# Masks at the heads of three chunks added by VectorE, and a new split of the lifts, in a graph attention layer

### What does this kernel compute?

```python
def _L1_gnn_ref(x, adj, W, a):
    Wh = x @ W
    e_src = Wh @ a[:d_out]
    e_dst = Wh @ a[d_out:]
    e = jax.nn.leaky_relu(e_src[:, None] + e_dst[None, :], 0.2)
    mask = (adj > 0) | jnp.eye(N, dtype=bool)
    e = jnp.where(mask, e, -9e15)
    alpha = jax.nn.softmax(e, axis=1)
    return alpha @ Wh
x = _layernorm(x + _L0_gnn_ref(x, L0_gnn_evals, adj, L0_gnn_t), axis=-1)
x = _layernorm(x + _L1_gnn_ref(x, adj, L1_gnn_W, L1_gnn_a), axis=-1)
```

### What does the change do?

Four tiles of chunk 1 and chunk 3 and two of chunk 2, at their heads, no longer get their masks by the accumulating DMA. Their int8 masks are loaded into two small buffers by SyncE's queue; VectorE lifts such a tile into PSUM banks 6 and 7 and adds the mask from there into the score tile. VectorE lifts five (chunk 1) or two (chunks 2 and 3) of its other tiles ahead of these. GpSimd lifts 18, 18 and 11 tiles in the three chunks instead of 16, 16 and 12. In chunk 1 the rows of the chunk before are finished from t = 10 instead of 14; the minima of the next chunk are searched at t = 25 and 26 instead of 27 and 28, the transposes ahead of them and the spreading behind them stand later in PE's list, and ScalarE's copies and row steps are shifted by a few tiles.

```diff
+    HAND_PAIRS = {0: (), 1: (0, 1), 2: (0,), 3: (0, 1)}
     POOL_TILES = {
         0: (27, 29, 31),
-        1: tuple(t for t in range(TILES) if t % 2 == 1),
-        2: tuple(t for t in range(TILES) if t % 2 == 1),
-        3: tuple(t for t in range(TILES) if t % 5 in (2, 4)),
+        1: tuple(t for t in range(4, TILES) if t % 2 == 1 or t in (8, 14, 20, 26)),
+        2: tuple(t for t in range(2, TILES) if t % 2 == 1 or t in (8, 14, 20)),
+        3: tuple(t for t in range(4, TILES) if t % 5 in (2, 4)),
     }
+    VECTOR_AHEAD = {0: 0, 1: 5, 2: 2, 3: 2}
+        hand = [2 * j + i for j in HAND_PAIRS[c] for i in range(2)]
+        VECTOR_ORDER[c] = own_tiles[:ahead] + hand + own_tiles[ahead:]
...
+    HAND_PLACES = (5, 6)
+    HAND_STEPS = {(c - 1, 14 + j): h for h, (c, j) in enumerate(HANDS) if h > 1}
...
+            def load_hand(h):
+                c, j = HANDS[h]
+                if h < len(HAND_PLACES):
+                    sp.wait_ge(nearest_turned, 2)
+                else:
+                    sp.wait_ge(hand_masked, 2 * (h - len(HAND_PLACES) + 1))
+                sp.dma_start(pen_places[HAND_PLACES[h % 2]], mask_dram[j, c, :, :, :]).then_inc(hand_in[h % 2], 16)
...
+            first_add = (1, len(HAND_PAIRS[1]))
...
-                    if c == 0:
+                    if c == 0 or (c, j) == first_add:
                         add_mask(c, j)
...
-                    if c > 0:
+                    if c > 0 and j not in HAND_PAIRS[c] and (c, j) != first_add:
                         add_mask(c, j)
...
             def turn_attended(i):
                 pe.wait_ge(shift_made, 2 + i // 2 + (1 if i // 2 < 3 else 0))
+                pe.wait_ge(hand_masked, 2 * sum(c <= i // 2 + 1 for c, _ in HANDS))
...
-                        if t == 16 and c + 1 < CHUNKS:
+                        if t == (18 if c == 1 else 20) and c + 1 < CHUNKS:
                             pe.wait_ge(rows_taken, 2 * c)
                             turn_nearest(c + 1, c + 2)
-                        if t == 19 and c + 1 < CHUNKS:
+                        if t == 23 and c + 1 < CHUNKS:
                             spread_least(c + 2)
...
-                        if t == 2 and c == JOINED:
+                        if t == (1 if c < JOINED else 2) and c > 1:
                             copy_attended(2 * c - 2)
                             copy_attended(2 * c - 1)
...
+                by_hand = t // 2 in HAND_PAIRS[c]
...
                 nc.vector.scalar_tensor_tensor(
-                    halves(score_tile(t)), halves(slope_src[:, c * CHUNK:(c + 1) * CHUNK]), slope_dst[:, t:t + 1],
+                    ps[:, 6:8, :] if by_hand else halves(score_tile(t)),
+                    halves(slope_src[:, c * CHUNK:(c + 1) * CHUNK]), slope_dst[:, t:t + 1],
                     first_shift if early else shift, ALU.min, ALU.add).then_inc(lifted_vector, 1)
...
+            def add_pen(c, t):
+                h = HANDS.index((c, t // 2))
+                dve.wait_ge(hand_in[h % 2], 16 * (h // 2 + 1))
+                dve.wait_ge(lifted_vector, lifts_by("vector", c, t))
+                nc.vector.scalar_tensor_tensor(halves(score_tile(t)),
+                                               halves(pen_places[HAND_PLACES[h % 2]][:, t % 2, :]),
+                                               1.0, ps[:, 6:8, :], ALU.mult, ALU.add).then_inc(hand_masked, 1)
...
-                    if t not in POOL_TILES[c]:
-                        lift(c, t)
-                    if c == 1 and t == 2:
+                    upto = VECTOR_ORDER[c].index(t) + 1 if t in VECTOR_ORDER[c] else lifted
+                    for tile in VECTOR_ORDER[c][lifted:upto]:
+                        lift(c, tile)
+                        if tile // 2 in HAND_PAIRS[c]:
+                            add_pen(c, tile)
+                    lifted = max(lifted, upto)
+                    if c == 1 and t == 3:
                         scale_first_sum()
                     if c == 1 and t == 6:
                         join_sums()
-                    if t == 14 and c < JOINED:
+                    begin = 10 if c == 1 else 14
+                    if t == begin and c < JOINED:
                         finish = finish_attention(2 * c - 2)
-                    if t == 20 and c < JOINED:
+                    if t == begin + 6 and c < JOINED:
                         finish = finish_attention(2 * c - 1)
...
-                    if c + 1 < CHUNKS and t in (27, 28):
-                        find_least(c + 2, t - 27)
+                    if c + 1 < CHUNKS and t in (25, 26):
+                        find_least(c + 2, t - 25)
```

More of the change, by code:

```diff
@@ L73, in build @@
     JOINED = CHUNKS - 1
+    HAND_PAIRS = {0: (), 1: (0, 1), 2: (0,), 3: (0, 1)}
     POOL_TILES = {
         0: (27, 29, 31),
-        1: tuple(t for t in range(TILES) if t % 2 == 1),
-        2: tuple(t for t in range(TILES) if t % 2 == 1),
-        3: tuple(t for t in range(TILES) if t % 5 in (2, 4)),
-    }
+        1: tuple(t for t in range(4, TILES) if t % 2 == 1 or t in (8, 14, 20, 26)),
+        2: tuple(t for t in range(2, TILES) if t % 2 == 1 or t in (8, 14, 20)),
+        3: tuple(t for t in range(4, TILES) if t % 5 in (2, 4)),
+    }
+    VECTOR_AHEAD = {0: 0, 1: 5, 2: 2, 3: 2}
+    VECTOR_ORDER = {}
+    for c in range(CHUNKS):
+        hand = [2 * j + i for j in HAND_PAIRS[c] for i in range(2)]
+        own_tiles = [t for t in range(TILES) if t not in POOL_TILES[c] and t not in hand]
+        ahead = VECTOR_AHEAD[c]
+        VECTOR_ORDER[c] = own_tiles[:ahead] + hand + own_tiles[ahead:]
     mask_dram = nc.dram_tensor("mask_dram", [PAIRS, CHUNKS, P, 2, CHUNK], int8, kind="Internal").ap()
@@ L151, in lifts_by @@
     def lifts_by(engine, c, t):
-        there = sum(len(POOL_TILES[b]) for b in range(c)) + sum(e <= t for e in POOL_TILES[c])
-        return there if engine == "pool" else c * TILES + t + 1 - there
+        if engine == "pool":
+            return sum(len(POOL_TILES[b]) for b in range(c)) + sum(e <= t for e in POOL_TILES[c])
+        return sum(len(VECTOR_ORDER[b]) for b in range(c)) + VECTOR_ORDER[c].index(t) + 1
     def whole(g, k):
@@ L162, in lows @@
         return sum(not whole(h, i) for h in range(g + 1) for i in range(TILES if h < g else k + 1))
+    HANDS = [(c, j) for c in range(CHUNKS) for j in HAND_PAIRS[c]]
+    HAND_PLACES = (5, 6)
+    HAND_STEPS = {(c - 1, 14 + j): h for h, (c, j) in enumerate(HANDS) if h > 1}
     def taken_after(task):
@@ L347, in build @@
         mask_added = [sem(f"mask_added{j}") for j in range(PAIRS)]
+        hand_in = [sem(f"hand_in{i}") for i in range(len(HAND_PLACES))]
+        hand_masked = sem("hand_masked")
         probs_ready = sem("probs_ready")
@@ L450, in _ @@
                 sp.wait_ge(x1_out[i], 16 * GROUPS // 2)
+            for h in range(2):
+                load_hand(h)
             load_x1(0)
@@ L453, in _ @@
                 for t in range(TILES):
+                    if (c, t) in HAND_STEPS:
+                        load_hand(HAND_STEPS[c, t])
                     if t in LATE_STEPS.get(c, ()):
@@ L527, in add_mask @@
             def add_mask(c, j):
-                pool.wait_ge(lifted_vector, lifts_by("vector", c, 2 * j + 1))
+                for t in (2 * j, 2 * j + 1):
+                    if t not in POOL_TILES[c]:
+                        pool.wait_ge(lifted_vector, lifts_by("vector", c, t))
                 if lifts_by("pool", c, 2 * j + 1) > 0:
@@ L928, in exponent @@
             def exponent(c, t):
-                act.wait_ge(mask_added[t // 2], 16 * (c + 1))
+                if t // 2 in HAND_PAIRS[c]:
+                    act.wait_ge(hand_masked, 2 * HANDS.index((c, t // 2)) + t % 2 + 1)
+                else:
+                    act.wait_ge(mask_added[t // 2], 16 * sum(t // 2 not in HAND_PAIRS[b] for b in range(c + 1)))
                 nc.scalar.activation(score_tile(t), score_tile(t), ACT.Exp, bias=bias_dst[:, t:t + 1], scale=-SCALE)\
@@ L1003, in _ @@
                     if c > 0:
-                        if t == 2 and c == JOINED:
+                        if t == (1 if c < JOINED else 2) and c > 1:
                             copy_attended(2 * c - 2)
                             copy_attended(2 * c - 1)
-                        if t == (15 if c < JOINED else 22):
+                        if t == (17 if c < JOINED else 22):
                             centre(GROUPS + 2 * c - 2)
-                        if t == (16 if c < JOINED else 23):
+                        if t == (18 if c < JOINED else 23):
                             scale_rows(GROUPS + 2 * c - 2)
-                        if t == (21 if c < JOINED else 26):
+                        if t == (23 if c < JOINED else 26):
                             centre(GROUPS + 2 * c - 1)
-                        if t == (22 if c < JOINED else 27):
+                        if t == (24 if c < JOINED else 27):
                             scale_rows(GROUPS + 2 * c - 1)
-                if c == 1:
```

(21 more changed lines are left out.)

### Where does the old version spend its time?

One profiled execution on the slowest core, in us unless ns is written; L12 is line 12 of the kernel. 1 busy time (PEld: TensorE's weight loads), 2 busy tenths in 40 slices (PEclk: granted clock), 3 DMA queues, 4 the chain that ended last, 5 costly groups with the idle time before them and its releaser, 6 DMA issues. The chain is left out here.

```text
span 797.0 us, 10824 instructions
## 1 busy us (share of the span) xinstructions
PE 756.5 (95%) x3358; PEld 518.4 (65%) x3358; DVE 639.9 (80%) x879; ACT 601.1 (75%) x886; POOL 417.4 (52%) x296
## 2 busy tenths in 40 slices
PE   7999999999999999999999999999997598999994
PEld 6788888888888888888877666545443253354441
DVE  5999999998775776789889779899579987989703
ACT  6788888886878787777777757859966777887582
POOL 1000000003676676777877767842965878679901
PEclk9999999999999999999999999999999899999998
DMA  8999999996879898997988995999899999999992
GB/s 340 415 416 416 416 415 417 417 412 252 274 270 321 288 308 283 323 313 265 355 289 309 318 337 164 296 251 263 236 300 268 277 305 299 290 285 287 286 287 86
DMA packets 100516, 246.05 MB, mean 309 GB/s; under 512 B 5842, under 2 KB 59252, under 8 KB 84212
## 3 DMA queue, kind: packets, MB, share of 16 engines
q1 hardware_dynamic: 90912, 178.28, 61.6%
q0 software_dynamic: 9216, 67.11, 30.9%
q10 hardware_dynamic: 340, 0.08, 0.0%
HBM read 174.15 MB, written 20.97 MB: 245 GB/s over the span
## 5 line engine op out<-in xcount | busy, mean ns | idle before, releaser
L501 POOL TENSOR_SCALAR mask<-adjT_high 128x512 int8<-128x512 f32 x96 | 155.7, 1624 | 250.5 <-ACT adjT_high L959 250.3
L1038 DVE TENSOR_TENSOR adjT_low<-ps,adjT_high 128x512 fp32r<-128x512 f32 x192 | 128.3, 684 | 52.2 <-ACT adjT_high L959 51.5
L1038 DVE TENSOR_TENSOR split_low<-work,split_high 128x1024 fp32r<-128x1024 f32 (+1 forms) x129 | 155.9, 1216 | 16.0 <-ACT split_high L840 4.4
L730 PEld LDWEIGHTS ps<-ident,work 128*128 128x128 f32 x1024 | 126.6, 140 | 52.3 <-issue 30.1
L840 ACT ACTIVATE split_high<-work 128x1024 fp32r<-128x1024 f32 x127 | 133.8, 1061 | 32.6 <-PE ps L581 24.1
L730 PE MATMUL ps<-ident,work 128*128 128x128 f32 x1024 | 152.9, 272 | 0.0
L959 ACT ACTIVATE adjT_high<-ps 128x512 fp32r<-128x512 f32 x192 | 113.1, 597 | 49.1 <-PE ps L730 44.1
L761 PE MATMUL ps<-work,values 128*128 128x512 f32 x256 | 115.5, 602 | 6.6 <-ACT work L931 6.5
L761 PE MATMUL ps<-late_rows,values 128*128 128x512 f32 x256 | 115.5, 607 | 3.7 <-ACT late_rows L931 3.7
L581 PE MATMUL ps<-split_high,adjT_high 128*128 128x512 f32 x256 | 100.6, 393 | 3.7 <-DVE split_low L1038 3.7
L581 PE MATMUL ps<-split_low,adjT_high 128*128 128x512 f32 x256 | 100.1, 391 | 0.0
(11 more groups left out here) (116 smaller groups left out, 1192.0 us busy)
## 6 DMA issues: line engine op xcount, KB each, us to landing
work<-in_adj SPq DMA_DIRECT2D x32, 2048.0 KB, 9.5
work<-in_adj SPq DMA_DIRECT2D x63, 1024.0 KB, 12.5
work<-mask_dram POOLq DMA_DIRECT2D x32, 1024.0 KB, 10.2
late_rows<-mask_dram POOLq DMA_DIRECT2D x32, 1024.0 KB, 8.9
mask_dram<-mask SPq DMA_DIRECT2D x64, 256.0 KB, 3.4
turned_pens<-mask_dram SPq DMA_DIRECT2D x34, 256.0 KB, 4.6
pens<-mask_dram SPq DMA_DIRECT2D x30, 256.0 KB, 5.1
x_rows<-in_x SPq DMA_DIRECT2D x32, 64.0 KB, 9.5
```

What stands on the lines that cost most here:

```text
L501: nc.gpsimd.tensor_scalar(mask[:, batch % MASKS, first:first + GW], turned_part(g, k), 0.0, None, ALU.is_le).then_inc(masks_pool, 1)
L730: mm = nc.tensor.transpose(ps[:, k % 4, u * P:(u + 1) * P], work[:, s, c:c + P], ident[:, :])
L1038: return nc.vector.tensor_tensor(low, whole, high.bitcast(fp32), ALU.subtract)
```

### How long did it take before?

| | before |
|---|---|
| median of the runs, us | 799.76 |
| profiled execution, its own time, us | 798.77 |
| span in the profile, us | 797.0 |
| PE busy | 756.5 us, 95% |
| VectorE (DVE) busy | 639.9 us, 80% |
| ScalarE (ACT) busy | 601.1 us, 75% |
| GpSimd (POOL) busy | 417.4 us, 52% |
| mean DMA rate | 309 GB/s |

### What was predicted before the run?

The prediction took VectorE as the late engine from 600 to 640 us, PE elsewhere at its own pace. About 8 us from VectorE's lifts plus 2 from earlier minima and heads gave 799.8 - 10 = 790 us, range 782 to 798.

### Faster or slower?

The edit cost 0.53% of the run time.

The changed kernel takes 803.86 us (median of 8 runs, 801.47 to 805.98) against 799.7 us before (8 runs): a ratio of 1.0053, 95% interval 1.0038 to 1.0068. It is slower by half a per cent; 790 was forecast, with a range of 782 to 798. The profiled execution took 805.98 us, with a span of 804.3.

A forecast was written before the change was run, and what follows sets the result against it.

The forecast's parts named there:

- The step that failed: Chunk 1, 600 to 640 us: VectorE is the late engine; 8.9 us less work there takes back about 8 us.
- seven lifts less behind the join: Chunk 1 behind the join: five VectorE lifts left of twelve; seven of 1.27 us are 8.9 us less.
- PE's idle time from 600 to 640 us: 5.2 + 7.2 = 12.4 us idle, plus 3 us lost to the lower clock: 15 us at most to win.
- The 12.3 us that GpSimd's mask issues waited for VectorE: Given as a sign that VectorE is the late engine from 600 to 640 us: mask issues wait for its lifts.
- The hole of 10.1 us: VectorE standing still for the end of chunk 0's sum; said to pay for most of the work put ahead.
- The earlier search for the minima: Earlier minima, and heads of chunks 2 and 3 without an accumulating DMA: about 2 us more taken back.
- The rival that was named: Chunks 1 and 2: GpSimd, some 74 us each against PE's 60, becomes late engine; 802 us; no own chance given.
- the counts and the prices of single instructions: VectorE: ten adds more, three lifts less, +8.9 us; GpSimd: three lifts of about 3.0 us more, five issues of 1.4 less.

### Why was the prediction wrong?

- The measured outcome. The change made the kernel 0.5% slower (803.86 us against 799.7; ratio 1.0053, 1.0038 to 1.0068) where 10 us less were forecast. The main cause is the order in which the steps now stand, not the work added: with the same instructions on every engine, and only three places moved, the changed kernel took 788.8 us (ratio 0.986, 0.9842 to 0.9877). The three places are five lifts of VectorE in chunk 1 (a lift makes a tile's scores) eight steps earlier; PE's transposes and spreading of the mask minima back at steps 16 and 19, in chunks 1 and 2; and the scaling of chunk 0's first sum ahead of the four hand-masked tiles. Each moved alone gave 5 to 6 us (798.0, 798.3 and 798.7 us). With the lifts or the scaling alone the kernel is just faster than the one before (0.9973, 0.9959 to 0.9986, and 0.9983, 0.9969 to 0.9996); with PE's places alone it is level with it (0.9989, 0.9973 to 1.0006). The gains of the first two overlap (together 797.2 us).

- What they have in common is chunk 2's shift, without which no tile of that chunk can be lifted. It was kept 60.2 us behind the join (the addition of the two parts of chunk 0's sum) before the change, 68.3 us behind it with the change, and 53.6 us behind it with all three moved. With the change PE began chunk 2 at 666.2 us instead of 663.5, and chunk 3 at 734.9 instead of 728.7.

- The step that failed: that VectorE paces the chunk by its sum of work, so that seven lifts less behind the join are 8.9 us won, about 8 of them out of PE's idle time. The count was right: twelve lifts became five, and they take 1.27 us each as before. But VectorE did not get through sooner. From the join to the last minimum it took 54.1 us before and after, with eleven lifts in it and then three. What took their place were waits for masks (3.7 and 1.8 us, against 0.5 before) and one small statistics instruction that stayed open 4.15 us instead of 0.16 while GpSimd lifted, 9.0 us more in all. PE's idle time from 600 to 640 us grew from 12.4 to 15.4 us. (The 12.3 us that GpSimd's mask issues waited for VectorE, read in the forecast as a wait of this stretch, are a sum over 545 to 790 us.)

- What the other engines wait for is the next lift, not the sum. The lifts done ahead were those of tiles 4 to 16, and the next, tile 18, stood behind 16 minima and ran at 616.8 us, where it had run at 615.7 before the change. GpSimd and PE, which had come through the tiles ahead of it sooner, waited 16.2 and 10.6 us for it. With the lifts eight steps earlier those waits and the long statistics instruction were gone, and the time was 798.0 us. How much this gap costs shows with the other two places moved: 793.5 us with it, 788.8 without. The statistics instruction is in that difference, and no run takes it apart.

- The hole of 10.1 us that VectorE had ahead of the join was to pay for the lifts and additions put there. It did: its wait there was 0.4 us in the changed kernel. Overlooked was what else stood behind them. The scaling of the first sum moved from 569.1 to 581.7 us, and the loads of the masks for the next minima are released by it: the first was issued at 583.0 us instead of 570.5, and VectorE then waited 3.7 us for it. Moved ahead of the hand-masked tiles, with the other two places already mended, the scaling took the time from 797.2 to 788.8 us.

- The earlier search for the minima (t = 25 and 26), with the heads of chunks 2 and 3, was forecast to give 2 us. The same change puts PE's spreading of them from step 19 to 23, and its transposes from 16 to 18 (chunk 1) or 20 (chunk 2), which stood in the diff and was not priced. In chunk 1 the minima were ready at 637.4 us, against 636.9 before; PE, held up by the gap, came to step 23 at 646.8 us, and VectorE waited 9.1 us. In chunk 2 VectorE waited 6.2 us for the transposes. With PE's places put back alone the kernel took 798.3 us, and the late tile 18 was still in its trace. ScalarE's copies of chunk 1's sum, put behind chunk 2's tile 1, were not priced either: PE waited 3.7 us for them; no run puts them back.

- The rival that was named, GpSimd with some 74 us of work per chunk as the late engine, gave a time near the measured one, 802 us, for a reason that did not hold; that is luck. GpSimd was busy 3.8 of 20 us from 600 to 620 us, waiting for VectorE, and the kernel of 788.8 us has the same 18, 18 and 11 lifts. Nor did VectorE's additions set the time: with all but 4 of their 1024 columns left out the kernel took 801.0 us, 2.8 us less for 10.6 us less work.

- What held: the counts and the prices of single instructions, and that the hole ahead of the join can take VectorE's work. A gain of the forecast's size can be had (799.3 to 788.8 us in the same set of runs), but from another kernel than the one forecast, and not where the forecast looked for it. In the trace of the 788.8 us kernel PE is still idle 1.4 + 9.3 = 10.7 us from 600 to 640 us, against 12.4 before the change, and the granted clock from 620 to 640 us is 0.74, against 0.77. Its gain shows in the shift of chunk 2, 4.6 us earlier than before the change (638.5 against 643.1 us), and in PE's start on chunk 3, 6.3 us earlier (722.4 against 728.7).

- Left open: the lifts and the scaling moved together, without PE's places, were not tried, so how far those two overlap is not known. Nor was the kernel before tried with its late lifts eight steps earlier, so the 10.5 us are not all shown to be the change's; with only the scaling and PE's places moved, the changed kernel took 793.5 us.

### What carries over to other kernels?

When work is taken out of an engine's in-order list, look up the next item that each other engine waits for, and where it stands in the list now; here the engine had eight lifts less to do and was ready no sooner. Follow small steps that slide along with a moved block (here a 1.22 us scaling that released loads) to what they release. Price every moved line of the diff, also those on engines that get no new work. And judge several placements together: three that each were worth 5 to 6 us alone were worth 15 together, but two of them, the lifts and the spreading, hardly more than one.

### What did the runs show of the hardware?

A small VectorE instruction can be held up over many instructions of GpSimd. With both operands in SBUF, a 128 x 4 addition that took 0.17 us once GpSimd was idle stayed open 29.73 us, while GpSimd ran 11 lifts of 128 x 1024, and ended when they ended (601.74 and 601.71 us); the kernel took 828.3 us. With one operand in PSUM the same short addition, beside the same GpSimd lifts, took 0.16 us. This is the wait that the changed kernel's detour over PSUM avoids for its hand-masked tiles. By the Trainium skill, "SBUF — State Buffer", section "Who interferes with whom", a VectorE instruction with two SBUF inputs contends with a GpSimd instruction that reads SBUF, and one with at most one SBUF input, outside the two-port modes, does not. These two runs agree, 29.73 against 0.16 us.

The kernel before has what looks like such a wait in a 128 x 4 instruction of its row statistics; it ends at 752.52 us, and a run of GpSimd's lifts at 752.49:

```profile
742.32 10.20 DVE L1106 TENSOR_SCALAR minus_mean<-mean_var 128x4 f32<-128x4 f32 x1
```

and the changed one has it in chunk 1, in the stretch that matters, for 4.15 us. It ends at 625.91 us, and GpSimd's lift at 625.87:

```profile
621.76 4.15 DVE L1138 TENSOR_SCALAR minus_mean<-mean_var 128x4 f32<-128x4 f32 x1
```

The same instruction took 0.16 us at its place in the kernel with all three moves. The instruction has one SBUF input. By the same section of the Trainium skill's "SBUF — State Buffer", `tensor_scalar` is among the operations that can take the port pair shared with GpSimd in a two-port mode; that it did so here is inferred from its length and its end alone.
